# Five joints of a vision tower: the first loads, low halves in the patches, attention's first tile, activation tables, the experts' first images, and the last block

## The chip, the cores and the metric

The kernel runs on one core of a Trainium2 chip. The metric is the device time of one launch in microseconds (us). Five engines work beside each other, each through its own program in order: PE (matmuls), DVE (VectorE), ACT (ScalarE), POOL (GpSimd) and SP (which only starts DMAs). ACT and POOL start DMAs too. Engines wait for each other on semaphores.

## The reference

Sixty-four images of 128 x 128 in three channels are cut into patches of 16 x 16, so that there are 64 tokens for each, 4096 in all, of width D = 192.

```python
x = einsum('bchpwq,dcpq->bhwd', patches, patch_w) + patch_b
x = layernorm(x, ln_g, ln_b) + sinusoidal_pe(N, D)
identity = x
x = ff(x)                     # gelu(y @ ff1_w + ff1_b) @ ff2_w + ff2_b, width 768
x = sparse_attn(x) + identity # windows of 64 tokens, 12 heads of 16
x = x + ff(x)
h = layernorm(x + attn(x))    # 12 heads over the 64 tokens of an image
scores = softmax(mean(h) @ Wg.T)          # 3 experts, top 1
out = scores[top] * (gelu(h @ W1[top] + b1[top]) @ W2[top] + b2[top])
h = layernorm(h + out)
```

## The kernel before

All products are of fp32 quality: each operand is split in a high part (a cast) and a low part (the operand less its high part), and PE adds three products. So every stage has, beside its matmuls, a cast (mostly ACT's) and a subtraction (mostly DVE's) for each tile of data and each weight. A tile is 512 tokens; there are 8.

The program is two halves, each one block in which every engine has its own written order of stages; between and behind them `clear` makes all engines meet, clears the semaphores and makes them meet again. The first half is `patch_stage`, `ff_stage` (ff1) and `att_stage` (at1); the second `ff_stage` (ff2), `att_stage` (at2, with a layernorm), `route_stage` and `moe_stage`. Between stages the state goes through DRAM. `tiles` and `blocks` call a `body(t, u)` for each tile, u being the buffer; first and last are written out, the others a loop.

**Patches.** SP loads a tile `raw` (six chunks of 512 columns, 1.5 MB), then the weights `wraw`, constants, and tile 1 (L173 to L189). ACT casts `xh` in three pieces of two chunks (L234), then `wh` (L261). Of the three low pieces `xl`, DVE makes two (L269) and POOL the third (L203). PE waits for the weights' low half (L318) and then embeds: for each of four blocks of 128 tokens six chunks by three matmuls of 192 columns, 72 matmuls a tile (L339 to L341). DVE adds the bias (L274), takes the statistics, POOL the power -0.5 (L209), DVE normalises (L288, L294), PE transposes (L350), ACT and DVE take the high and low half out (L299, L303), POOL stores (L215). On DVE, a `body(t)` is split(t+1), normalize(t), finish(t-1); on PE it is embed(t+1), transposes(t).

**Attention.** In each tile PE projects queries, keys (`ks`) and values. Keys and queries have to stand in other partitions for the scores, each head in its own, and this is done by DMAs: `place_k` (L835, 32 KB each) and `place_q` (L842, 128 KB each), 40 K and 10 Q a tile at full count. For tile 0, SP issues 16 K and 4 Q, POOL 8 K and 2 Q; for the later ones SP issues 24 K and 6 Q. Values are brought into blocks by copies of ACT and POOL (`place_values`, L827 and L938), in two parts v = 0 and 1; for tile 0 both stand ahead of the loop of slots. In a slot of the loop PE makes scores (L1232 to L1241), ACT the exponential (L1046), POOL its low half (L957), PE turns it and multiplies it by the values (L1298).

**Experts.** `route_stage` ends in 35 steps of DVE that make lists of images by expert. `moe_stage` takes ten blocks of eight images by these lists; an image is 48 KB and its address is read from the list. SP and ACT load images (L1525), SP the weights (L1548, L1554); POOL has the power (L1585) and stores (L1531); after the last block SP stores four of its eight halves (L1531) and POOL four.

ACT holds one table of functions at a time: a function that isn't in it needs an `ACT_TABLE_LOAD`, which stands in front of the instruction that uses it.

## Time and profile before

| | us |
|---|---|
| median of 3 runs | 1040.35 (1039.79 to 1044.24) |
| the profiled execution's own time | 1042.75 |
| its span, first to last instruction | 1041.1 |
| PE busy | 874.6 (84%) |
| DVE busy | 695.9 (67%) |
| ACT busy | 556.2 (53%) |
| POOL busy | 379.7 (36%) |
| mean of PE's granted clock | 0.926 of full |

A row of the timeline gives the start, the duration, the engine (with a q: its queue of DMA issues), the line, the operation and its tensors; in brackets the engine's idle time before it and who ended that. "x2" is two instructions in a run, whose duration is that of both.

### The profile page before, as it was taken

How to read it: one execution, taken by the hardware profiler on the slowest of the kernel's cores; microseconds unless marked ns; L12 is line 12 of the kernel's file. 1: busy time of each engine (PE TensorE's matmuls, PEld its weight loads, DVE VectorE, ACT ScalarE, POOL GpSimd, SP SyncE). 2: the span in 40 equal slices, each digit the busy share in tenths (PEclk: the TensorE clock that was granted, in tenths of full speed). 3: DMA queues.
4: the chain of work that ended last, by engine and by line, in shares of the span. 5: the costliest groups of instructions: out<-in, count | busy, mean ns of one | idle time of the engine just before them, and what ended most of it. 6: DMA issues, size and time to landing. Idle time of an engine off the chain costs nothing.

```text
span 1041.1 us, 21962 instructions
## 1 busy us (share of the span) xinstructions
PE 874.6 (84%) x7066; PEld 760.4 (73%) x7066; DVE 695.9 (67%) x1615; ACT 556.2 (53%) x926; POOL 379.7 (36%) x398
## 2 busy tenths in 40 slices
PE   4897999966999999729999859999999638999980
PEld 4897788855877788617887748999988527888870
DVE  3999766643666666516887627788888525888882
ACT  3432544445887778605455446777777116655520
POOL 2334100033455555500232245666677200333332
PEclk9899999997999999969999979999999559999995
DMA  7364577556455554225666655455541036766721
GB/s 282 146 229 177 207 264 272 181 160 165 102 156 153 152 154 116 92 93 167 240 237 243 213 146 137 113 144 156 149 115 48 28 99 244 256 215 229 259 77 26
DMA packets 113610, 172.85 MB, mean 166 GB/s; under 512 B 61952, under 2 KB 71744, under 8 KB 108544
## 3 DMA queue, kind: packets, MB, share of 16 engines
q1 hardware_dynamic: 92288, 119.75, 36.3%
q0 software_dynamic: 11328, 33.11, 9.3%
q10 hardware_dynamic: 9920, 19.07, 6.0%
q8 instruction: 39, 0.64, 0.3%
q14 instruction: 35, 0.29, 0.1%
HBM read 94.21 MB, written 40.85 MB: 130 GB/s over the span
## 4 chain that ended last, share of the span: by engine, by line
PE 22%; issue 15%; POOL 5%; DMA 3%; DVE 3%; ACT 3%; SPq 2%; POOLq 2%; DVEq 0%; ACTq 0%
PE at_po L1298 3%; POOL out L1531 2%; DMA ff_x<-x 2%; SPq L835 2%; POOLq L1519 2%; PE at_sc L1232 1%; PE at_pt L1278 1%; POOL ff_el L530 1%; POOL mo_rstd L1585 1%; PE at_sc L1241 1%; PE at_sc L1234 1%; PE at_sc L1233 1%; PE ff_hid L85 1%; PE ff_hid L86 1%; PE ff_hid L87 1%
## 5 line engine op out<-in xcount | busy, mean ns | idle before, releaser
L957 POOL TENSOR_TENSOR at_el<-at_ee,at_eh 128x768 f16<-128x768 f32 x64 | 105.6, 1649 | 155.0 <-ACT at_eh L1049 85.3
L569 ACT ACTIVATE ff_g<-ff_hid,ff_bias 128x512 f32<-128x512 f32 x96 | 65.8, 689 | 109.8 <-PE ff_hid L89 109.7
L1129 DVE TENSOR_REDUCE at_mx<-at_sc 128x12 fp32r<-128x768 f32 x64 | 61.3, 958 | 38.9 <-PE at_sc L1234 37.5
L617 DVE TENSOR_TENSOR ff_gl<-ff_g,ff_gh 128x512 fp32r<-128x512 f32 x96 | 82.3, 858 | 3.3
L615 DVE CAST ff_gh<-ff_g 128x512 fp32r<-128x512 f32 x96 | 45.2, 471 | 58.3 <-ACT ff_g L569 56.7
L1298 PE MATMUL at_po<-all_vb,at_et 128*128 128x68 bf16 x1920 | 72.4, 196 | 13.6 <-DVE at_ot L1137 7.0
L1232 PE MATMUL at_sc<-all_kb,all_q 128*128 128x256 f32 x192 | 60.4, 315 | 27.7 <-DMA all_q<-at_ks 20.3
L1298 PEld LDWEIGHTS at_po<-all_vb,at_et 128*128 128x128 f16 x1920 | 65.3, 98 | 24.0 <-issue 21.0
L938 POOL TENSOR_TENSOR all_vb<-at_vt,at_one 64x576 bf16<-64x576 bf16 x64 | 73.0, 1141 | 5.0 <-ACT at_vt L1012 2.5
L339 PE MATMUL pe_emb<-pe_wh,pe_xh 128*128 128x192 f32 x192 | 56.8, 296 | 20.3 <-DVE pe_wl L318 14.4
L1046 ACT ACTIVATE at_ee<-at_sc 128x768 f32<-128x768 f32 x64 | 51.9, 811 | 36.9 <-PE at_sc L1241 36.6
L1620 ACT ACTIVATE mo_g<-mo_hid,mo_w 128x512 f32<-128x512 f32 x60 | 41.1, 685 | 55.7 <-PE mo_hid L89 37.7
L1720 PE MATMUL mo_acc<-mo_w,mo_gh 128*128 128x384 f32 x240 | 70.1, 363 | 0.2 <-DVE mo_ya L1659 0.2
L1531 POOL DMA_DIRECT2D out<-mo_out x76 | 40.6, 534 | 59.1 <-issue 47.7
L1721 PE MATMUL mo_acc<-mo_w,mo_gl 128*128 128x192 f32 x240 | 60.6, 253 | 0.0
L1232 PEld LDWEIGHTS at_sc<-all_kb,all_q 128*128 128x128 f32 x192 | 37.3, 194 | 31.8 <-issue 21.8
L340 PE MATMUL pe_emb<-pe_wl,pe_xh 128*128 128x192 f32 x192 | 55.9, 291 | 0.0
L341 PE MATMUL pe_emb<-pe_wh,pe_xl 128*128 128x192 f32 x192 | 55.8, 291 | 0.0
L339 PEld LDWEIGHTS pe_emb<-pe_wh,pe_xh 128*128 128x128 f32 x192 | 40.1, 209 | 21.1 <-DVE pe_wl L318 14.4
L1234 PE MATMUL at_sc<-all_kb,all_q 128*128 128x256 f32 x192 | 55.3, 288 | 0.0
L1233 PE MATMUL at_sc<-all_kb,all_q 128*128 128x256 f32 x192 | 55.3, 288 | 0.0
L1049 ACT CAST at_eh<-at_ee 128x768 f16<-128x768 f32 x64 | 53.3, 832 | 2.0
(278 smaller groups left out, 2881.4 us busy)
## 6 DMA issues: line engine op xcount, KB each, us to landing
mo_w<-expert_first SPq DMA_DIRECT2D x10, 1539.0 KB, 6.2
mo_w<-expert_second SPq DMA_DIRECT2D x10, 1248.0 KB, 8.5
pe_raw<-patches SPq DMA_DIRECT2D x8, 1536.0 KB, 6.5
ff_x<-x SPq DMA_DIRECT2D x16, 768.0 KB, 6.7
all_kb<-at_ks SPq DMA_DIRECT2D x368, 32.0 KB, 2.1
all_q<-at_ks SPq DMA_DIRECT2D x92, 128.0 KB, 3.2
at_res<-x ACTq DMA_DIRECT2D x12, 768.0 KB, 8.5
x<-pe_out POOLq DMA_DIRECT2D x8, 768.0 KB, 3.9
```

Of the source, the lines that this page charges most:

```text
L339: nc.tensor.matmul(o, h, w0, start=c == 0, stop=False)
L569: nc.scalar.activation(g[:, n % HB], hid[n % HB][:], ACT.Gelu_apprx_tanh, bias=bias[:, f:f + 1]).then_inc(s_g, 1)
L617: nc.vector.tensor_tensor(gl[:, n % RING], g[:, n % HB], gh[:, n % RING].bitcast(F32), ALU.subtract).then_inc(s_gl, 1)
L938: return lambda dst, src: nc.gpsimd.tensor_tensor(dst, src, ones, ALU.mult)
L957: nc.gpsimd.tensor_tensor(el[:, j % 2], ee[:, j % 2], eh[:, j % 2], ALU.subtract).then_inc(s_el, 1)
L1129: nc.vector.tensor_reduce(mx[:], s3, AX.X, ALU.max).then_inc(s_mx, 1)
L1232: nc.tensor.matmul(o_, qh, kh, start=g != 1, stop=False, skip_group_check=True)
L1233: nc.tensor.matmul(o_, qh, kl, start=False, stop=False, skip_group_check=True)
L1234: last = nc.tensor.matmul(o_, ql, kh, start=False, stop=True, skip_group_check=True)
L1298: last = nc.tensor.matmul(o_, et[:, j % 2, e, P * hp:P * hp + P], vb[:, uu, :, 3 * jj + v, hp], start=k == 0, stop=k == len(terms) - 1)
L1531: eng.dma_start(out_d[bass.ds(rows, TOK), :], out[TOK * i:TOK * i + TOK, u, j]).then_inc(sem, 16)
L1720: nc.tensor.matmul(o, h, both, start=f == 0, stop=False, skip_group_check=True)
```

## The change

1. Patches, start: SP loads the weights first and then tile 0 in three pieces with a semaphore each; ACT casts the weights first, DVE makes their low half first. The constants are waited for at the first transposes and no longer before the first embedding.
2. Patches, every tile: the third low piece too is DVE's; POOL subtracts nothing.
3. A one-column activation on `warm` brings the table for the feed-forward's gelu, the exponential and the experts' gelu in at an earlier place of ACT's order.
4. Attention's first tile: SP issues 4 Q and 6 K, ACT 10 K, POOL 8 K and 2 Q as before. The second part of tile 0's values moves into the loop's slots.
5. Experts' start: the lists are waited for up to step 33 of 35, and SP loads two images, then the first weights, then two images.
6. End: the last block's variance, power and write are in two halves of two images' pairs; the stores of the last two blocks are eight on SP and eight on ACT, none on POOL; `clear(second_half)` is gone.

```diff
-        sp.dma_start(raw[:, 0], patches[0]).then_inc(s_ld[0], 16)
         sp.dma_start(wraw[:], w_patch).then_inc(s_w, 16)
+        for k in range(PC // 2):
+            sp.dma_start(raw[:, 0, 2 * k:2 * k + 2], patches[0][:, 2 * k:2 * k + 2]).then_inc(s_first[k], 16)
...
-        def split(t, u):
-
-            need(pool, s_emb, BLK * (t - 1))
-            for k, c in enumerate(range(OWN, PC, 2)):
-                pool.wait_ge(s_hi, PC // 2 * t + c // 2 + 1)
-                nc.gpsimd.tensor_tensor(xl[:, u, c:c + 2], raw[:, u, c:c + 2], xh[:, u, c:c + 2].bitcast(F32),
-                                        ALU.subtract).then_inc(s_lo_pool, 1)
...
+        act.wait_ge(s_w, 16)
+        nc.scalar.copy(warm[:], wraw[:, 0:1])
+        nc.scalar.copy(wh[:], wraw[:]).then_inc(s_wh, 1)
         split(0, 0)
-        act.wait_ge(s_w, 16)
-        nc.scalar.copy(wh[:], wraw[:]).then_inc(s_wh, 1)
...
-            for k, c in enumerate(range(0, OWN, 2)):
+            for k, c in enumerate(range(0, PC, 2)):
...
-        split(0, 0)
         dve.wait_ge(s_wh, 1)
         nc.vector.tensor_tensor(wl[:], wraw[:], wh[:].bitcast(F32), ALU.subtract).then_inc(s_wl, 1)
+        split(0, 0)
...
-        pe.wait_ge(s_const, 48)
...
         def transpose(t, u):
+            if isinstance(t, int) and t == 0:
+                pe.wait_ge(s_const, 48)
...
+        nc.scalar.activation(warm[:], warm[:], ACT.Gelu_apprx_tanh)
...
-        place_first(0, 0)
-        place_rest(0, 0)
+        made(0, 1)
+        place_q(sp, 0, 1, 0, 0, s_pl[1])
+        place_q(sp, 0, 1, 1, TOK, s_pl[1])
+        place_k(sp, 0, 0, 0, 0, s_pl[0], range(3))
...
-        for v in range(2):
-            second_rest(0, v)
-            await_values(pool, 0, v)
-            for i in range(2):
-                place_own(None, 0, 0, v, i)
+        second_rest(0, 0)
+        await_values(pool, 0, 0)
+        for i in range(2):
+            place_own(None, 0, 0, 0, i)
...
-            value_first(0, v)
-            value_second(0, v)
-            value_third(0, v)
-            place_other(0, v, 0)
+        project(0, 0, 2)
+        act.wait_ge(s_qkl, 1)
+        place_k(act, 0, 0, 1, TOK, s_pl[0])
+        place_k(act, 0, 0, 0, 0, s_pl[0], range(3, 4))
+        value_first(0, 0)
+        value_second(0, 0)
+        value_third(0, 0)
+        place_other(0, 0, 0)
         project(1, 1, 0)
+        nc.scalar.activation(warm[:], warm[:], ACT.Exp)
         tiles(act, lambda t, u: [slot(t, u, j) for j in range(BLK)], NT, 2)
...
-        eng.wait_ge(s_d, STEPS)
+        eng.wait_ge(s_d, STEPS - 2)
...
-        load1(0, 0)
         sp.wait_ge(given[0], 16 * IMGS // 4)
         sp.wait_ge(given[1], 16 * IMGS // 4)
-        for s in range(GRP // 2):
+        for s in range(GRP // 4):
+            load_image(sp, 0, 0, s)
+        load1(0, 0)
+        for s in range(GRP // 4, GRP // 2):
             load_image(sp, 0, 0, s)
         blocks(sp, body)
 
...
-        for j in range(BLK):
-            store_image(sp, NB - 1, (NB - 1) % 2, j, 1, s_end)
-        sp.wait_ge(s_end, 16 * BLK)
+        for p in (NB - 2, NB - 1):
+            for j in range(BLK):
+                store_image(sp, p, p % 2, j, 0, s_end)
+        sp.wait_ge(s_end, 16 * 2 * BLK)
...
-            pool.wait_ge(s_ve, p + 1)
-            nc.gpsimd.tensor_tensor(rstd[:], ve[:], half[:], ALU.pow).then_inc(s_rt, 1)
-            for j in range(BLK):
-                for i in range(1 if ended(b) else 2):
-                    store_image(pool, p, u, j, i, s_st[u])
+            for k, at in enumerate(pairs(b)):
+                pool.wait_ge(s_ve, p + 1 + k)
+                nc.gpsimd.tensor_tensor(rstd[:, at], ve[:, at], half[:, at], ALU.pow).then_inc(s_rt, 1)
+            if not final(b):
+                for j in range(BLK):
+                    for i in range(2):
+                        store_image(pool, p, u, j, i, s_st[u])
...
+        for p in (NB - 2, NB - 1):
+            for j in range(BLK):
+                store_image(act, p, p % 2, j, 1, s_enda)
+        act.wait_ge(s_enda, 16 * 2 * BLK)
...
+            def variance(k, at):
+                dve.wait_ge(s_ag, BLK * b + at.stop)
+                nc.vector.tensor_scalar(ve[:, at], mv[:, at, 1], EPS, None, ALU.add).then_inc(s_ve, 1)
+
+            def write(k, at):
+                dve.wait_ge(s_rt, b + 1 + k)
+                need(dve, s_st[u], 8 * GRP * (b - u))
+                for j in range(at.start, at.stop):
+                    nc.vector.tensor_scalar(out[:, u, j], yb[:, j], mv[:, j, 0:1], rstd[:, j:j + 1], ALU.subtract,
+                                            ALU.mult).then_inc(s_o, 1)
...
+                if last and j == BLK - 1:
+                    write(0, parts[0])
+                if last and j == BLK // 2 - 1:
+                    variance(0, parts[0])
+            variance(len(parts) - 1, parts[-1])
+            write(len(parts) - 1, parts[-1])
...
-    clear(second_half)
```

DVE's program, from its start (`pe_wl` is the weights' low half, `pe_xl` a piece of a tile's). Before:

```order
L269 TENSOR_TENSOR pe_xl<-pe_raw,pe_xh 128x1024 x2
L318 TENSOR_TENSOR pe_wl<-pe_wraw,pe_wh 128x1152
L320 TENSOR_TENSOR pe_cst<-pe_cst,pe_lnb 128x192
L269 TENSOR_TENSOR pe_xl<-pe_raw,pe_xh 128x1024 x2
L274 TENSOR_TENSOR pe_y<-pe_emb,pe_cst 128x768
L278 BN_STATS pe_st<-pe_y 128x6 x4
L281 MEMSET pe_mark 128x1
```

and after:

```order
L307 TENSOR_TENSOR pe_wl<-pe_wraw,pe_wh 128x1152
L259 TENSOR_TENSOR pe_xl<-pe_raw,pe_xh 128x1024 x3
L310 TENSOR_TENSOR pe_cst<-pe_cst,pe_lnb 128x192
L259 TENSOR_TENSOR pe_xl<-pe_raw,pe_xh 128x1024 x3
L264 TENSOR_TENSOR pe_y<-pe_emb,pe_cst 128x768
L268 BN_STATS pe_st<-pe_y 128x6 x4
L271 MEMSET pe_mark 128x1
```

The weights' low half has moved in front of the pieces, and a pair has become three, here as in every tile.

ACT's program at the head of the first attention (`at_ks` are projected keys or queries, `at_vt` and `at_vr` parts of the values, `all_vb` the placed ones). Before:

```order
L995 ACTIVATE at_ks<-at_pq,at_cols 128x2x256
L1078 CAST at_idr<-at_idraw 128x256
L1079 CAST at_idh<-at_idf 128x128
L1080 ACTIVATE at_neg<-at_idf 128x128
L1004 CAST at_vt<-at_pv 128x2x192
L1008 CAST at_vt<-at_vr 128x2x192
L1012 CAST at_vt<-at_vr 128x2x192
L827 COPY all_vb<-at_vt 64x36x16 x2
L1004 CAST at_vt<-at_pv 128x2x192
L1008 CAST at_vt<-at_vr 128x2x192
L1012 CAST at_vt<-at_vr 128x2x192
L827 COPY all_vb<-at_vt 64x36x16 x2
L995 ACTIVATE at_ks<-at_pq,at_cols 128x2x256 x2
```

and after:

```order
L1068 CAST at_idr<-at_idraw 128x256
L1069 CAST at_idh<-at_idf 128x128
L1070 ACTIVATE at_neg<-at_idf 128x128
L985 ACTIVATE at_ks<-at_pq,at_cols 128x2x256
L825 DMA all_kb<-at_ks 16x512 x10
L994 CAST at_vt<-at_pv 128x2x192
L998 CAST at_vt<-at_vr 128x2x192
L1002 CAST at_vt<-at_vr 128x2x192
L817 COPY all_vb<-at_vt 64x36x16 x2
L985 ACTIVATE at_ks<-at_pq,at_cols 128x2x256
L1080 ACT_TABLE_LOAD
L1080 ACTIVATE all_warm<-all_warm 128x1
```

One of two chains of values has gone behind the first exponential, ten DMAs stand ahead of the other, and the table is loaded a projection earlier.

POOL's program, the end (`mo_rstd` is the power). Before, the last store of block 8, the power of block 9 and the first stores of it:

```order
L1531 DMA out<-mo_out 64x192
L1585 TENSOR_TENSOR mo_rstd<-mo_ve,mo_half 128x4
L1519 TENSOR_LOAD all_lists
L1519 ISA x2
L1531 ISA
L1531 DMA out<-mo_out 64x192
```

and after, from the last store in the loop:

```order
L1528 ISA
L1528 DMA out<-mo_out 64x192
L1496 REGISTER_ALU
L1496 COMPARE_AND_BRANCH
L1586 TENSOR_TENSOR mo_rstd<-mo_ve,mo_half 128x4
L1586 TENSOR_TENSOR mo_rstd<-mo_ve,mo_half 128x2 x2
```

Eight stores in front of the last power, and four behind it, are gone from POOL; the power is there once for block 8 and in two halves for block 9.

## Rows read from the trace of the kernel before

**Rows 1.** Timeline at the start: start us, us, instruction, idle before and its releaser.
```profile
7.50 2.94 ACT L234 CAST pe_xh<-pe_raw 128x1024 fp32r<-128x1024 f32 x3 [5.30 <-DMA pe_raw<-patches]
...
10.34 1.15 ACT L261 CAST pe_wh<-pe_wraw 128x1152 fp32r<-128x1152 f32 x1
...
11.52 2.83 DVE L318 TENSOR_TENSOR pe_wl<-pe_wraw,pe_wh 128x1152 fp32r<-128x1152 f32 x1 [0.59 <-ACT pe_wh L261]
...
14.40 0.53 PE L339 MATMUL pe_emb<-pe_wh,pe_xh 128*128 128x192 f32 x1 [14.40 <-DVE pe_wl L318]
...
25.12 0.96 DVE L274 TENSOR_TENSOR pe_y<-pe_emb,pe_cst 128x768 f32<-128x768 f32 x1 [7.83 <-PE pe_emb L341]
```

**Rows 2.** Timeline of DVE, POOL and PE in the tiles of patches.
```profile
41.76 5.18 DVE L269 TENSOR_TENSOR pe_xl<-pe_raw,pe_xh 128x1024 fp32r<-128x1024 f32 x2
...
43.44 2.41 POOL L203 TENSOR_TENSOR pe_xl<-pe_raw,pe_xh 128x1024 fp32r<-128x1024 f32 x1
...
46.97 0.96 DVE L274 TENSOR_TENSOR pe_y<-pe_emb,pe_cst 128x768 f32<-128x768 f32 x1
...
46.99 0.53 PE L339 MATMUL pe_emb<-pe_wh,pe_xh 128*128 128x192 f32 x1 [2.88 <-DVE pe_xl L269]
...
53.92 2.36 DVE L269 TENSOR_TENSOR pe_xl<-pe_raw,pe_xh 128x1024 fp32r<-128x1024 f32 x2
...
98.63 0.96 DVE L274 TENSOR_TENSOR pe_y<-pe_emb,pe_cst 128x768 f32<-128x768 f32 x1 [0.76 <-PE pe_emb L341]
...
105.51 1.94 PE L350 MATMUL pe_tr<-pe_ident,pe_x 128*128 128x128 f32 x8 [6.05 <-DVE pe_out L303]
```

**Rows 3.** Timeline of ACT, PE and SP at the head of the first attention.
```profile
223.95 0.69 ACT L995 ACTIVATE at_ks<-at_pq,at_cols 128x512 fp32r<-128x512 f32 x1 [1.93 <-PE at_pq L89]
...
234.12 0.47 ACT L1004 CAST at_vt<-at_pv 128x384 bf16<-128x384 f32 x1
...
238.73 0.69 ACT L995 ACTIVATE at_ks<-at_pq,at_cols 128x512 fp32r<-128x512 f32 x1
...
239.17 0.55 PE L1232 MATMUL at_sc<-all_kb,all_q 128*128 128x256 f32 x1 [10.27 <-DMA all_q<-at_ks]
...
240.23 10.08 SPq L835 DMA_DIRECT2D all_kb<-at_ks  x16
...
262.33 0.35 PE L1232 MATMUL at_sc<-all_kb,all_q 128*128 128x256 f32 x1 [0.86 <-DMA all_q<-at_ks]
```

**Rows 4.** Chain of waits at the second attention: start us, us, what.
```profile
631.93 1.96 DMA all_kb<-at_ks
```

**Rows 5.** Timeline of SP and ACT at the experts' start.
```profile
842.14 14.63 SPq L1525 DMA_DIRECT2D mo_xt<-h  x12
...
849.20 0.40 ACT L1600 COPY mo_xt<-mo_xt 128x256 f32<-128x256 f32 x1 [18.58 <-DMA mo_xt<-h]
...
856.47 1.28 ACT L1620 ACT_TABLE_LOAD   x1 [3.67 <-PE mo_hid L89]
```

**Rows 6.** Windows, the end: us, busy us by engine, PE clock, DMA share, GB/s.
```profile
1029.40:1041.10 11.70, 0.00 (x0) 0.00 (x0) 0.00 (x0) 0.00 (x0) 0.00 (x0) 0.50 0.00 0
```

**Rows 7.** Windows in the patches, and in the first attention's placing.
```profile
34.00:43.20 9.20, 9.11 (x83) 8.94 (x81) 8.92 (x24) 4.05 (x7) 1.73 (x2) 1.00 0.47 174
...
47.00:57.80 10.80, 10.80 (x69) 10.80 (x70) 9.00 (x24) 0.43 (x2) 4.31 (x3) 0.70 0.57 212
...
234.00:236.00 2.00, 0.00 (x0) 0.00 (x0) 0.56 (x1) 1.09 (x3) 1.31 (x3) 0.50 0.28 61
```

**Rows 8.** Timeline of DVE and POOL at the end.
```profile
1019.49 0.17 DVE L1669 TENSOR_SCALAR mo_ve<-mo_mv 128x4 f32<-128x4 f32 x1
...
1021.19 1.04 POOL L1585 TENSOR_TENSOR mo_rstd<-mo_ve,mo_half 128x4 f32<-128x4 f32 x1
...
1026.78 0.53 POOL L1531 DMA_DIRECT2D out<-mo_out  x1 [0.62 <-issue]
```

**Rows 9.** Timeline of POOL between the two halves.
```profile
461.83 0.09 POOL L522 MEMSET ff_el<- 1x1 f32 x1 [6.24 <-POOLq L1849]
```

More of the change, by code:

```diff
@@ L217, in body @@
         def body(t, u):
-            if not (isinstance(t, int) and t >= NT - 1):
-                split(t + 1, 1 - u)
             if not (isinstance(t, int) and t == NT):
@@ L827, in place_values, with place_k @@
         copy(dst, src).then_inc(sem, 1)
-    def place_k(eng, u, b, g, r, sem):
-        for hh in range(4):
+    def place_k(eng, u, b, g, r, sem, heads=range(4)):
+        for hh in heads:
             for i in range(2):
@@ L1071, in slot @@
                 value_first(t + 1, 0)
-            if j == 0 and not (isinstance(t, int) and not 1 <= t < NT):
+            if j == 0 and not (isinstance(t, int) and t >= NT):
                 value_first(t, 1)
-        for j in range(3):
+        for j in range(2):
             project(0, 0, j)
@@ L1179, in vector @@
             project(0, 0, j)
-        for v in range(2):
-            rest(0, v)
+        rest(0, 0)
         project(1, 1, 0)
@@ L1329, in tensor @@
         pe.wait_ge(s_wl, WCH)
-        for v in range(2):
-            values(0, 0, v)
+        values(0, 0, 0)
         project(1, 1, 0)
@@ L1455, in route_stage, with moe_stage @@
     return Stage(sync, None, scalar, vector, tensor), listed
-def moe_stage(nc, sems, stored, given, listed, hidden, lists, weights, first, second, ident_d, out_d):
+def moe_stage(nc, sems, stored, given, listed, warm, hidden, lists, weights, first, second, ident_d, out_d):
     UN = 4
@@ L1635, in scalar @@
             load_image(act, 0, 0, s)
+        nc.scalar.activation(warm[:], warm[:], ACT.Gelu)
         duplicate(0, 0)
```

74 lines of the change are left out of this document (34 added, 40 removed).

## The prediction

> **What bounds the kernel now.** I read the page's shares of busy time first: PE is busy 84% of the span, DVE 67%, ACT 53%, POOL 36%, so PE bounds the whole and an edit pays only where PE stands idle. Then the slices, which show where that is: the first slice, the patch stage, the heads of both attentions, the start of the experts and the end. Then the timeline of each such place, engine by engine, for what ends PE's wait, then the windows for clock and DMA share, and the chain of waits in the second attention.
>
> At the start PE does nothing for 14.40 us, and the last thing before it is the low half of the weights on DVE [rows 1]. Inside the patch stage DVE sets the pace: its additions L274 come 25.12, ..., 98.63, that is 10.50 us apart over seven tiles (98.63 less 25.12), and PE waits for its subtractions [rows 1, 2]. In attention PE waits 10.27 us for SP's placing of tile 0, and again at 262.33 for tile 1 [rows 3]; the chain of the second attention ends the same placing with a DMA at 631.93 [rows 4]. At the experts ACT waits for images, and PE for ACT [rows 5]. At the end nothing is busy and nothing moves for 11.7 us [rows 6].
>
> **Patches: start.** Before, the order is patches (landed 7.50), ACT's casts 2.94, weights' cast 1.15, DVE 2.83 for the low half beside POOL [rows 1]. The bytes stay the same and are only sorted: the weights are 0.59 MB beside the 1.57 MB of a tile of patches (128 x 1152 and 128 x 3072 of 4 bytes). Alone in front I have them landed at about 4.9, between 3 (their share of the 7.50) and 7.5 (all that lands together). Then wh 1.15 to 6.1, the low half of the weights on DVE 1.4 alone (L318 took 2.83 beside POOL's subtraction, and a pair of L269 5.18 in place of 2.36 when POOL has its own [rows 2]) to 7.5, low half of the first piece 1.2 to 8.7. PE starts at about 8.9. The third piece lands at about 9.2, and with its cast (a third of 2.94) and subtraction (half of 2.36) is ready at 11.4, about when PE wants it. From PE's start to L274 it was 10.72 [rows 1], so L274 comes at about 20.1 instead of 25.12: 5.0 gained. Bounds: 3 (weights landed with the pieces) to 6.
>
> **Patches: tiles.** A DVE tile is now the work that is not splitting plus three subtractions. From L274 at 46.97 to the next pair of subtractions at 53.92 are 6.95 us; three at 1.18 make 3.54; together 10.5. Before, a pair took 2.36 alone and 5.18 beside POOL's [rows 2] (two more such pairs at 4.92). So the old tiles were 9.3 or about 12, and the new ones are all 10.5. The first tile has no finish (1.4 less): 9.1. Five at 10.5, and the last, without a split, 6.95: L274 of tile 7 at 20.1 + 9.1 + 52.5 + 6.95 = 88.65. The last transposes stood 6.88 behind it (105.51 against 98.63), now 95.5: **10.0 gained in the stage**, of which 5.0 from the start and 5.0 from tiles. That is 12 of waits (7.9 in the three pairs, the rest DVE beside POOL in the first tile and DVE's waits for PE) against six added subtractions, 7.1. What hides PE: embedding and transposes of a tile take 9.2 of the 10.5 us at the full clock [rows 7]. 1.3 us are idle in each tile, and that is the weak point: after PE had waited 2.88 before 46.99 [rows 2] the granted clock was at its lower level, 1.2 GHz, for most of 47.0 to 57.8, mean 0.70 [rows 7]. But the new idle comes in pieces of about 0.3 to 0.5, one ahead of each subtraction's matmuls, and one fall of the old length, 6.8 us at half speed, costs 3.4. The slack takes that: an embedding starts with its first piece, 6.95 + 1.18 = 8.1 after the L274 two tiles before its own, takes 8.1 and 1.1 of these waits, and is wanted at 21.0, so 3.7 are left. So no term for it. Bounds of the stage: gain 4 to 12.
>
> **Attention's first tile, twice.** SP now issues 10 instead of 20, ACT 10 new ones, POOL its 10 as before. At SP's 0.63 us each (10.08 for 16 [rows 3]) SP is done 6 to 7 us earlier. ACT's ten, at that price 6.5, follow its row at 223.95 and end at 231.1; they stand in front of its first value chain, which waits for POOL's own placing till then anyhow. Of two value chains of 4.6 us (234.12 to 238.73) only one is left ahead. ACT then reaches L995 of the next projection at 231.1 + 4.6 = 235.7 in place of 238.73 [rows 3], and DVE's low half lets SP start tile 1 at 237.2 in place of 240.23. PE itself could begin tile 0 at 233.7 in place of 239.17, 5.5 earlier, but tile 1 is 30 issues on SP alone, 22.1 us from the first to PE's start on it (240.23 to 262.33). That becomes the gate, and gives back 2.4: tile 1's scores at 259.2, **3.1 gained**. The same sum in the second attention, where the chain already runs through SP's issues to 631.93 [rows 4]: **3.2**. What is late next is that very tile 1, which isn't split. The second value chain that moves into slot 0 lands on ACT and POOL, which are idle there behind PE. The exp table (1.28) goes from in front of the first exp to a place where ACT waits; in the sum it lies behind the gate. Bounds for each: 0 to 5.5.
>
> DMA stood at 0.28 of its capacity while SP alone was placing [rows 7], so the queue of issues is the limit and not the transfers. Against this stands a sentence of the Trainium skill, DMA: Bandwidth & Descriptors, Issuing engines are not separate DMA queues: concurrent issue saves only the sequencer's time, which it calls usually small beside the DMA. By that rule attention would gain nearly nothing; by the row it gains the issue time. I go by the row and keep the rule as a rival.
>
> **Tables for Gelu in the two feed-forward stages.** PE is busy on both sides of these loads; 0 (bounds 0 to 0.5 each).
>
> **Experts' start.** `listed` is let go 0.43 earlier. SP's images 2 and 3 keep their place, at 1.22 us an issue (14.63 for 12), since w1 only moves into the middle; w1 comes 2.4 later and is wanted at 853.9. ACT waits for images until 849.20; the table's 1.28 at 856.47 [rows 5] stood in front of the first gelu while PE had one more chunk to do, of which about 0.6 reached PE. **0.8** (−2 if w1 is late, to 2).
>
> **End.** The last power starts at 1021.19, right behind eight stores of POOL's, though its operand was there at 1019.66 [rows 8]. Now no stores are ahead. The first half's power comes at about 1016; the second half's variance, behind the extra write of 0.6, at 1020.1, power to 1021.0, write to 1021.7. SP and ACT each issue their last two by 1023.5 (before: POOL by 1027.31 [rows 8]), landed, at the median of 1.9 for such a store, at 1025.4. Then the exit. Before, the last store landed at about 1029.2 and 11.7 us of nothing followed [rows 6]. In the first half the way from POOL's last issue to the next instruction is 6.24 us, landing included, with the same barriers and clearing [rows 9]. So barriers and clearing are the small part (0 to 2.9; I take 1.2, now gone) and the large part differs between halves as POOL's count of DMAs does: 34 in the first, 126 in the second, counted from its program. I take it as POOL's own exit, which starts when POOL has no more work. POOL is free at 1021.1 where it was 1029.2: 8.1, and 1.2: **9.3**. The wait itself stays at about 10 and ends last, at 1031.8. Bounds: 5.0 (it starts only when the last store has landed, 3.8 + 1.2) to 15 (it is gone).
>
> **Sum.** 10.0 + 3.1 + 3.2 + 0 + 0.8 + 9.3 = 26.4. The profiled run took 1042.75 (span 1041.1 and 1.65 around it), so 1016.3; the median of the runs is 2.4 below it, so **1014**. Below 0.5%, 5.2 us, I call it the same.
>
> **Rivals.**
> 1. The exit is short: with few DMAs outstanding on POOL the empty stretch goes. For it, the first half's is 6.2 in all; against it, before the last one all had landed as well and it lasted. End 5.7 earlier: 1008. 15%.
> 2. PE's clock eats the tiles: with idle in every tile it is low in most, and the tiles take 11.2 or more, or the start is bound by the transfers. Stage gains 4 to 5: 1019.5. For it, the 0.70 after one wait; against it, the slack of 3.7. 12%.
> 3. Three queues collide: the residual loads, two of 768 KB, now go out while others place, and issues get slower by as much as they are spread. Gain 0 to 1 in each attention: 1019. Against it the 0.28 above. 10%. This is also what the rule of the Trainium skill named above would give.
> 4. The exit counts from the last landing, or ACT's own first DMAs lengthen something there: 1018. 6%.
> 5. Slower: the clock stays at 1.2 GHz through whole embeddings. PE's matmuls of 192 columns then come 0.21 apart (in the first tile, at the slow rate), 72 make 15.3, and with 1.9 of transposes a tile is 17.3, 6.8 above DVE's. Four such tiles eat the gain of 26; seven give 1040 − 16.4 + 44 = 1068. For it, every tile now has PE waiting at its head; against it, the clock rose again within the tile. 3%.
> 6. A tile 0 that isn't gated by tile 1, up to 2.4 more gained in each attention: 1009. 4%.
>
> The forecast has 50%, its own range 1011 to 1017. The range 1006 to 1021 leaves out the slower rival and the tails of the others. Faster by over 0.5% is every case but the fifth and bad tails: 0.95, same 0.02, slower 0.03.
>
> **What would show it.** PE's first row at 8.9; L259 never above 1.2 each, L274 rows 10.5 apart; last transposes at about 95.5. In both attentions the placing of tile 0 by SP, ACT and POOL ends within about a microsecond, and PE's next wait there is for tile 1. The last DMA of SP and ACT lands well before the end, with an empty stretch of some 6 us behind it. Wrong would be: the first PE row after 10.5; clock below 0.9 over the patches; a DMA of ACT above 1 us; an empty end of under 2 or over 9 us.

## The result and the profile after

| | before | after |
|---|---|---|
| median, us | 1040.07 (1038.57 to 1044.24, 4 runs) | 1025.34 (1023.12 to 1031.07, 4 runs) |
| the profiled execution's own time | 1042.75 | 1025.66 |
| its span | 1041.1 | 1023.8 |
| mean of PE's granted clock | 0.926 | 0.932 |

The ratio is 0.986, with a 95% interval of 0.9811 to 0.991: the change takes 14.7 us off, between 9.4 and 19.7. The sign was forecast and the size was not: 26.4 us were expected, and 1025.34 lies 4.3 us above the range. The two profiled executions are 17.1 us apart.

The most useful reading is that of marks: the same event on PE in both traces, and how much earlier it comes after the change. Where that number grows, the change gains; where it shrinks, something gives back. The entry of an attention is here its first projection of values (L96); its slots are counted from 0, four to a tile; a block of the experts is marked by its first product with the gelu's low half.

| mark | before | after | earlier by |
|---|---|---|---|
| PE's first row | 14.40 | 8.88 | 5.5 |
| first matmul of ff1 | 107.10 | 96.87 | 10.2 |
| entry of at1 | 223.75 | 213.65 | 10.1 |
| scores of tile 0, at1 | 239.17 | 224.65 | 14.5 |
| scores of tile 1, at1 | 262.33 | 250.69 | 11.6 |
| slot 8, at1 | 286.49 | 276.42 | 10.1 |
| entry of at2 | 594.76 | 583.28 | 11.5 |
| scores of tile 1, at2 | 633.88 | 622.83 | 11.1 |
| slot 8, at2 | 659.05 | 649.51 | 9.5 |
| route_stage | 829.20 | 818.51 | 10.7 |
| experts' first transposes | 849.75 | 840.56 | 9.2 |
| experts' block 3 | 922.68 | 912.56 | 10.1 |
| experts' block 4 | 937.68 | 932.61 | 5.1 |
| PE's last row | 1010.60 | 1005.50 | 5.1 |
| the last instruction | 1041.07 | 1023.76 | 17.3 |

So the patches gave 10.2, both attentions about nothing, the experts took 5 away at one single place, between blocks 3 and 4, and the end gave 12.2.

**Patches.** The timeline of ACT, DVE and PE at the start, where [rows 1] had the first embedding at 14.40:

```profile
5.06 1.15 ACT L250 CAST pe_wh<-pe_wraw 128x1152 fp32r<-128x1152 f32 x1
6.24 1.36 DVE L307 TENSOR_TENSOR pe_wl<-pe_wraw,pe_wh 128x1152 fp32r<-128x1152 f32 x1 [6.24 <-ACT pe_wh L250]
8.88 0.50 PE L326 MATMUL pe_emb<-pe_wh,pe_xh 128*128 128x192 f32 x1 [8.88 <-DVE pe_xl L259]
20.30 0.96 DVE L264 TENSOR_TENSOR pe_y<-pe_emb,pe_cst 128x768 f32<-128x768 f32 x1 [1.54 <-PE pe_emb L328]
```

And DVE in two of the tiles, which answers to the pairs of [rows 2]:

```profile
46.42 3.50 DVE L259 TENSOR_TENSOR pe_xl<-pe_raw,pe_xh 128x1024 fp32r<-128x1024 f32 x3
49.95 0.96 DVE L264 TENSOR_TENSOR pe_y<-pe_emb,pe_cst 128x768 f32<-128x768 f32 x1
56.91 3.50 DVE L259 TENSOR_TENSOR pe_xl<-pe_raw,pe_xh 128x1024 fp32r<-128x1024 f32 x3
60.44 0.96 DVE L264 TENSOR_TENSOR pe_y<-pe_emb,pe_cst 128x768 f32<-128x768 f32 x1
```

The weights' low half took 1.36 where it had taken 2.83. Three subtractions take 3.50 together, none waits, and L264 comes 10.49 later each time. PE's granted clock is 0.99 from 8.9 to 95.3, where it was 0.92 over the stage before.

**First attention.** The timeline of the queues and of PE, against [rows 3]:

```profile
212.78 3.90 SPq L832 DMA_DIRECT2D all_q<-at_ks  x4
213.89 7.97 ACTq L825 DMA_DIRECT2D all_kb<-at_ks  x10
216.72 5.36 SPq L825 DMA_DIRECT2D all_kb<-at_ks  x6
224.65 0.55 PE L1225 MATMUL at_sc<-all_kb,all_q 128*128 128x256 f32 x1 [7.19 <-DMA all_kb<-at_ks]
227.97 10.07 SPq L825 DMA_DIRECT2D all_kb<-at_ks  x16
250.69 0.55 PE L1225 MATMUL at_sc<-all_kb,all_q 128*128 128x256 f32 x1 [1.97 <-DMA all_kb<-at_ks]
```

Both queues end at 222 and PE starts tile 0 14.5 us earlier than before. While the three engines issue (212.8 to 222.1) the DMA engines are busy to a share of 0.92. But tile 1's placing starts at 227.97 (12.3 earlier, of which 10.1 is the head start), and PE stands 1.97 at it. Right behind that wait, the windows of the same 3.4 us of work, first after and then before (columns as in [rows 6]):

```profile
250.70:254.10 3.40, 3.40 (x14) 3.17 (x15) 0.99 (x2) 0.62 (x2) 2.12 (x3) 0.50 0.23 52
```

```profile
262.40:265.80 3.40, 3.40 (x29) 2.98 (x30) 2.05 (x6) 2.24 (x5) 2.44 (x2) 1.00 0.23 52
```

PE is busy throughout in both, but does 14 matmuls in one and 29 in the other: the granted clock is 0.50, the level of 1.2 GHz, after a wait of 1.97, and 1.00 after the wait of 0.86 in [rows 3].

**Second attention.** SP, POOL, PE, and a window at the end of tile 0's placing:

```profile
589.50 1.42 POOL L832 DMA_DIRECT2D all_q<-at_ks  x2
590.12 1.42 SPq L902 DMA_DIRECT2D at_res<-x  x2
597.28 0.55 PE L1225 MATMUL at_sc<-all_kb,all_q 128*128 128x256 f32 x1 [10.66 <-DMA all_q<-at_ks]
622.83 0.55 PE L1225 MATMUL at_sc<-all_kb,all_q 128*128 128x256 f32 x1 [2.81 <-DMA all_kb<-at_ks]
```

```profile
593.00:595.00 2.00, 0.00 (x0) 0.00 (x0) 0.00 (x0) 1.17 (x2) 1.38 (x2) 0.50 1.00 339
```

The last small DMAs of Q are issued by 590.92, and PE waits for one of them until 597.28. In between all DMA engines are busy (share 1.00): the two residual loads of 768 KB were issued at 590.12, at the same time.

**Experts' loop.** SP, ACT and PE between blocks 3 and 4:

```profile
908.42 0.33 SPq L1551 DMA_DIRECT2D mo_w<-expert_second  x1
918.48 9.86 SPq L1522 DMA_DIRECT2D mo_xt<-h  x8
929.99 0.40 ACT L1602 COPY mo_xt<-mo_xt 128x256 f32<-128x256 f32 x1 [4.15 <-DMA mo_xt<-h]
930.52 1.97 PE L1725 MATMUL mo_tr<-mo_idf,mo_xt 128*128 128x128 f32 x8 [3.85 <-ACT mo_xt L1602]
```

The same two SP rows before:

```profile
918.71 0.34 SPq L1554 DMA_DIRECT2D mo_w<-expert_second  x1
921.82 9.79 SPq L1525 DMA_DIRECT2D mo_xt<-h  x8
```

Between the two rows lie 9.7 us after and 2.8 before, and SP waits for no semaphore there. The trace's records of SP's own instructions show where the time is: from the branch that jumps back to the loop's start to the next instruction are 5.60 us (0.26 before), and 0.7 behind it come 2.97 more (1.45). The images are late by that, ACT waits for them, and PE for ACT. The DMA view of the gap, 908.9 to 914.5, has two queues (transfers, MB, share of the 16 DMA engines):

```profile
q1 hardware_dynamic: 202, 2.12, 93.4%
q14 instruction: 1, 0.01, 0.3%
```

The first is data; the second is a piece of program, 8 KB, which starts at 912.94. The same view of the kernel before, 919.2 to 921.9, has q1 alone.

**End.** POOL, DVE, the last stores, and the window behind them, against [rows 6, 8]:

```profile
1004.65 11.84 SPq L1528 DMA_DIRECT2D out<-mo_out  x8
1009.25 0.70 POOL L1586 TENSOR_TENSOR mo_rstd<-mo_ve,mo_half 128x2 f32<-128x2 f32 x1 [5.20 <-DVE mo_ve L1665]
1013.48 0.70 POOL L1586 TENSOR_TENSOR mo_rstd<-mo_ve,mo_half 128x2 f32<-128x2 f32 x1 [3.52 <-DVE mo_ve L1665]
1014.21 0.67 DVE L1671 TENSOR_SCALAR mo_out<-mo_yb,mo_mv,mo_rstd 128x192 f32<-128x192 f32 x2 [0.81 <-POOL mo_rstd L1586]
```

```profile
1019.40:1023.80 4.40, 0.00 (x0) 0.00 (x0) 0.00 (x0) 0.00 (x0) 0.00 (x0) 0.50 0.00 0
```

The empty stretch is 4.4 us where it was 11.7. POOL's last power ends at 1014.2. What follows on POOL, its exit, is one record, a DRAIN at the end of the block, from 1013.66 for 9.91 us (before from 1028.99 for 10.36).

### The profile page after: what moved, and what is told of

Read it like the earlier page. It is cut to its first block, busy times and chain, and to the rows that moved or that the text cites. A ratio compares the mean times of both kernels' runs of the same rounds, so it can differ in the third digit from the quotient of the medians.

```text
span 1023.8 us, 21951 instructions
## 1 busy us (share of the span) xinstructions
PE 876.8 (86%) x7066; PEld 761.6 (74%) x7066; DVE 694.3 (68%) x1624; ACT 557.8 (54%) x932; POOL 351.7 (34%) x379
## 4 chain that ended last, share of the span: by engine, by line
PE 20%; issue 15%; POOL 5%; DVE 4%; DMA 4%; ACT 3%; SPq 2%; POOLq 2%; ACTq 1%; DVEq 0%
PE at_po L1291 2%; DMA ff_x<-x 2%; POOL out L1528 2%; SPq L825 2%; PE at_pt L1271 1%; POOLq L1516 1%; PE at_sc L1225 1%; POOL ff_el L519 1%; POOL mo_rstd L1586 1%; DMA all_kb<-at_ks 1%; PE at_sc L1234 1%; PE ff_hid L85 1%; PE at_sc L1227 1%; PE at_sc L1226 1%; DMA h<-at_out 1%
## 5 line engine op out<-in xcount | busy, mean ns | idle before, releaser
L605 DVE CAST ff_gh<-ff_g 128x512 fp32r<-128x512 f32 x96 | 48.4, 504 | 57.7 <-ACT ff_g L559 57.5
L607 DVE TENSOR_TENSOR ff_gl<-ff_g,ff_gh 128x512 fp32r<-128x512 f32 x96 | 79.6, 829 | 3.3
L326 PE MATMUL pe_emb<-pe_wh,pe_xh 128*128 128x192 f32 x192 | 55.4, 288 | 11.2 <-DVE pe_xl L259 10.6
L85 PE MATMUL ff_hid<-ff_x,ff_wh 128*128 128x512 f32 x96 | 39.0, 406 | 17.8 <-DVE ff_wh L432 16.8
L1705 DVE TENSOR_TENSOR mo_gl<-mo_g,mo_gh 128x512 fp32r<-128x512 f32 x60 | 38.8, 687 | 20.8 <-ACT mo_gh L1627 20.8
```

What stands on the lines that cost most here:

```text
L326: nc.tensor.matmul(o, h, w0, start=c == 0, stop=False)
L607: nc.vector.tensor_tensor(gl[:, n % RING], g[:, n % HB], gh[:, n % RING].bitcast(F32), ALU.subtract).then_inc(s_gl, 1)
```

## The experiments

Each ratio is to the kernel before on the same chip. The first two sets were timed in three rounds, the last in five. In the expectations, theory A is the one that stands behind the kernel's edit, B its rival. Medians of before were 1042.72, 1041.55 and 1041.63 us.

| kernel | median, us | ratio, 95% |
|---|---|---|
| a1_again | 1027.92 | 0.9848 (0.9791 to 0.9904) |
| a2_att_as_before | 1025.72 | 0.9839 (0.9791 to 0.9888) |
| a3_root_on_act | 1021.68 | 0.9788 (0.9740 to 0.9836) |
| a4_images_then_w1 | 1022.40 | 0.9802 (0.9756 to 0.9849) |
| b1_loop_moved | 1021.93 | 0.9797 (0.9749 to 0.9844) |
| b2_all | 1007.89 | 0.9676 (0.9640 to 0.9712) |
| b3_att_tweaks | 1018.44 | 0.9772 (0.9741 to 0.9803) |
| b4_before_moved | 1044.89 | 1.0044 (1.0020 to 1.0068) |
| d1_att_new | 1022.93 | 0.9801 (0.9767 to 0.9835) |
| d2_att_old | 1025.12 | 0.9828 (0.9795 to 0.9861) |
| d3_clear_kept | 1024.38 | 0.9823 (0.9790 to 0.9857) |
| d4_third_on_pool | 1027.73 | 0.9844 (0.9808 to 0.9880) |

**a1_again: is the loss between blocks 3 and 4 an accident of one execution?** No edit.

> The changed kernel once more, unaltered. Its trace showed SP idle for 5.6 us at its jump back to the start of the experts' loop (908.93 to 914.54), and PE 3.85 us later for it. Theory A (where the loop stands in SP's program): the jump costs 5 to 6 us again, PE's block there is 20 us long instead of 15, time 1025. Theory B (chance of this execution): the jump takes 0.3 us as in the kernel before, and the profiled run is at 1019 to 1021. The median ratio to the kernel before stays 0.984 to 0.988 in A.

The loss is there again: 20.3 us from block 3 to 4 in place of 15.0, with 5.79 us at SP's jump. It is a property of the program.

**a2_att_as_before: what is the attention edit worth?** The placing, the values and the order of the first tile as before, all else as after.

```
-        made(0, 1)
-        place_q(sp, 0, 1, 0, 0, s_pl[1])
-        place_q(sp, 0, 1, 1, TOK, s_pl[1])
-        place_k(sp, 0, 0, 0, 0, s_pl[0], range(3))
+        place_first(0, 0)
+        place_rest(0, 0)
...
-        place_k(act, 0, 0, 1, TOK, s_pl[0])
-        place_k(act, 0, 0, 0, 0, s_pl[0], range(3, 4))
```

> The changed kernel with attention's first tile placed and its values made as before, in both attentions; everything else as changed. Theory A (the gain at tile 0 is given back at tile 1, where PE waits for SP's placing and its clock falls): within 2 us of the changed kernel, scores of the sixth slot as far from the stage's start as before. Theory B (the joint gains the 6.3 us forecast and the loss is elsewhere): 5 to 7 us slower than the changed kernel, 1031. Theory C (it costs): 1 to 3 us faster than the changed kernel, from the second attention.

The time was as good as with the edit, which looked like "worth nothing". The trace says otherwise: the loss between blocks 3 and 4 is gone (the jump takes 0.26). This kernel has 20 more instructions on SP ahead of the experts' loop, so two things were changed at once. In the attention itself it does worse than after: 11.6 ahead at the entry of at1, 7.1 at slot 8. Its row at tile 1:

```profile
252.74 0.55 PE L1223 MATMUL at_sc<-all_kb,all_q 128*128 128x256 f32 x1 [5.11 <-DMA all_kb<-at_ks]
```

The old order waits 5.11 here and not the 0.86 of [rows 3]. About half of the difference is PE's: its first slots had run at a higher clock (mean 0.92 over 230 to 236, against 0.77 over 242 to 248 before), and slot 3 starts 1.7 us sooner after the entry. The other half is SP's: tile 1's placing starts as far from the entry as before (16.6 us, 16.5) but takes 21.9 us from its first issue to its last in place of 20.0. By slot 8 the two attentions lose 4.6 and 0.4 against the kernel before, with the very placing that the kernel before has.

**a3_root_on_act: does POOL's exit run from POOL's last work?** For the last block ACT takes the root and DVE its reciprocal, in place of POOL's power.

```
-            for k, at in enumerate(pairs(b)):
-                pool.wait_ge(s_ve, p + 1 + k)
-                nc.gpsimd.tensor_tensor(rstd[:, at], ve[:, at], half[:, at], ALU.pow)...
+            nc.scalar.activation(root[:, at], ve[:, at], ACT.Sqrt).then_inc(s_sq, 1)
...
+                    nc.vector.reciprocal(rstd[:, at], root[:, at]).then_inc(s_rc, 1)
```

> The changed kernel, but the last block's power -0.5 is ACT's square root and DVE's reciprocal, so that POOL has nothing to do after block 8's power at about 1004. Theory A (the empty end is POOL's own exit of some 10 us, which starts when POOL has no more work, whatever the others do): POOL's exit ends at about 1014, the last stores of SP and ACT land at 1017.5 and set the end; 5 to 6 us faster than the changed kernel. Theory B (the wait starts with the last store or belongs to the end of the launch): the empty stretch stays 5 to 6 us behind the last landing, within 1 us of the changed kernel.

POOL's last row, SP's last stores and the end:

```profile
1006.36 1.04 POOL L1588 TENSOR_TENSOR mo_rstd<-mo_ve,mo_half 128x4 f32<-128x4 f32 x1 [2.17 <-DVE mo_ve L1672]
1008.00 11.69 SPq L1530 DMA_DIRECT2D out<-mo_out  x8
```

```profile
1019.00:1021.70 2.70, 0.00 (x0) 0.00 (x0) 0.00 (x0) 0.00 (x0) 0.00 (x0) 0.50 0.30 73
```

POOL's exit takes 10.27 us by its record, but from 1006.54, so it is over before the stores have landed (share 0.30 in the window). From PE's last row to the end are 13.0 us in place of 18.3. The exit is a fixed piece of about ten microseconds that starts when POOL is free, as theory A had it; with POOL free early it costs nothing.

**a4_images_then_w1: why did the experts' start gain nothing?** All four first images ahead of w1.

```
-        for s in range(GRP // 4):
+        for s in range(GRP // 2):
             load_image(sp, 0, 0, s)
         load1(0, 0)
-        for s in range(GRP // 4, GRP // 2):
-            load_image(sp, 0, 0, s)
```

> The changed kernel, but SP loads all four of its first images before the first expert's weights. In the changed kernel images 2 and 3 stand behind the 1.5 MB of weights and ACT waits until 840.02. Theory A (they queue behind the weights' bytes): ACT starts 2.5 to 3.5 us earlier, the weights come 2.5 us later and just in time, and the kernel is 1 to 3 us faster than the changed one. Theory B (they are late by the issue of the addresses alone): ACT starts 0 to 0.5 us earlier, no difference in time.

```profile
832.55 4.29 SPq L1522 DMA_DIRECT2D mo_xt<-h  x4
838.73 0.41 ACT L1600 COPY mo_xt<-mo_xt 128x256 f32<-128x256 f32 x1 [0.28 <-DMA mo_xt<-h]
```

ACT has its images 6.2 us behind SP's first of them. After the change it was 10.3 (829.76 to 840.02): images 2 and 3 stood behind the 1.5 MB of w1. From route_stage to block 0 this kernel gains 2.4 on before, the change lost 0.6: 3.0 for one order of issues.

**b1_loop_moved: is it the position of SP's loop?** Forty waits that are long fulfilled, 20 instructions in the program, ahead of `listed` on SP.

```
+        for _ in range(40):
+            sp.wait_ge(s_id, 16)
         listed(sp)
```

> The changed kernel with 20 more instructions in SP's program ahead of the experts' loop (waits on a semaphore long reached), which moves that loop from instruction 626 to 646, where it stood in the kernel before and in the kernel with attention as before; its jump back stands 288 behind. Theory A (what the jump costs depends on where the loop lies in SP's program): SP's jump takes 0.3 us and no longer 5.6, block 4 to 5 is 15 us, 4 to 6 us faster than the changed kernel, 1020. Theory B (it depends on something else that the joints brought, e.g. the load on the DMA engines at that moment): the jump still takes 5 to 6 us and the time stays at 1025.

```profile
909.35 0.34 SPq L1551 DMA_DIRECT2D mo_w<-expert_second  x1
912.48 9.92 SPq L1522 DMA_DIRECT2D mo_xt<-h  x8
```

The jump takes 0.25, the two rows stand 2.8 apart as before, and the median is 1021.93: with instructions added, the medians are 3.4 and 6 us under those of the unaltered kernel (1025.34, 1027.92), though their intervals overlap; in the traces PE takes 132.6 us from block 0 to its last row in place of 138.0 and 138.3.

**b4_before_moved: the same the other way, in the kernel before.** Two hundred such waits, 100 instructions.

```
+        for _ in range(200):
+            sp.wait_ge(s_id, 16)
         listed(sp)
```

> The kernel before with 100 more instructions of that kind ahead of SP's experts' loop, so that it starts at instruction 746 and jumps back at 1034. Nothing else is changed. Theory A (with 626 slow and 646 fast, both 288 long, the loop is slow where its start and its end are further than two boundaries of 128 instructions apart: 746 and 1034 are): the jump takes 5 to 6 us in place of 0.3, and the kernel is 3 to 6 us slower than before. Theory B (no such rule): the jump takes 0.3 us and the time is that of the kernel before, within 1 us.

```profile
917.14 0.34 SPq L1554 DMA_DIRECT2D mo_w<-expert_second  x1
924.61 10.05 SPq L1525 DMA_DIRECT2D mo_xt<-h  x7
```

Now the kernel before has the stall, 6.03 us at the jump, PE loses 5.8 from block 0 to its last row, and the whole is 0.4% slower, with an interval that leaves out no change at all. It is less than the stall, because at the end POOL's stores, which are late there, catch up by 1.8.

**b3_att_tweaks: what gates tile 1?** b1 (with 80 waits, so that the loop stands at 650), with eight of tile 1's K placed by POOL under a semaphore of its own, and the residual loads moved behind SP's first K of tile 1.

```
         place_k(sp, 0, 0, 0, 0, s_pl[0], range(3))
+        place_first(1, 1)
...(residual loads)
+        place_rest(1, 1)
...
+        place_k(pool, 1, 0, 1, TOK, s_k1)
```

> The changed kernel with SP's loop moved (24 instructions), and in both attentions two edits: POOL issues 8 of tile 1's K, and SP's two residual loads go behind its first K of tile 1. Theory A (tile 1's placing on SP is the gate, and the residual loads delay the end of tile 0's placing in the second attention): PE's wait for tile 1 (1.97 and 2.81 us before) is gone or under 0.5, its clock doesn't fall there, scores of tile 0 in the second attention 2 us earlier; each attention 2 to 5 us faster, the kernel 5 to 8 us faster than the changed kernel with the loop moved, 1013 to 1016. Theory B (another engine is the gate in tile 0's slots): under 1 us in each attention, 1019 to 1021.

```profile
245.86 0.79 PE L85 MATMUL at_pq<-at_x,at_wh 128*128 128x512 f32 x1 [2.46 <-DMA at_x<-y]
592.15 0.55 PE L1237 MATMUL at_sc<-all_kb,all_q 128*128 128x256 f32 x1 [7.03 <-DMA all_kb<-at_ks]
615.16 0.79 PE L85 MATMUL at_pq<-at_x,at_wh 128*128 128x512 f32 x1 [3.67 <-DMA at_x<-x]
```

Half of it held. PE no longer waits for tile 1's placing. In at2 it starts tile 0 10.4 us behind the entry, 4.1 sooner than before; the changed kernel gained only 0.5 there. But b1, which has the residual loads in their old place, starts at 11.5, so of these 3.6 us the run itself shows 1.1. The rest is seen when the traces are laid side by side. POOL's last query is issued 7.6 to 7.8 us behind the entry in all of them. In the eight programs with this placing and the residual loads unmoved, that is sixteen first tiles, five have the first residual load at 6.7 to 7.2, ahead of it, and start tile 0 at 12.5 to 14.5. Seven have it at 8.1 to 8.7, behind it, and start at 10.8 to 11.5. The four between, 7.8 to 8.0, start at 11.4 to 14.3. With the loads moved (b3, b2) it is 10.3 to 11.2. So the bulk loads hold up tile 0 where they go out first, in either attention, and whether they do differs from trace to trace of the same placing. PE now waits for a later tile's rows, 2.46 and 3.67. From the entry to slot 8 at1 has gained 1.1 and at2 lost 1.2 against before, where b1 loses 2.1 and 1.9. The median is 3.5 under b1's, with intervals that overlap.

**d1_att_new and d2_att_old: the attention edit by itself, with SP's loop good in both.** d1 is b1 again, d2 is a2 again.

> The changed kernel with SP's experts' loop moved to instruction 646, once more, as the yardstick of this set (attention's first tile by three queues, values as changed). Expected 1020 to 1022.

> The changed kernel with attention's first tile placed and its values made as before; its loop on SP stands at 646 of itself. The same in all else as the yardstick. Theory A (attention's joint gains only what SP starts earlier with tile 1, 1 to 2 us in each attention): 2 to 4 us slower than the yardstick. Theory B (the joint gains nothing, the apparent gain was chance): within 1 us of it. Theory C (the forecast): 6.3 us slower.

1022.93 against 1025.12, and their twins in the earlier sets 1021.93 against 1025.72: 2.2 and 3.8 us, the same sign twice, with intervals that overlap. From the entry to slot 8 the trace of d1 loses 1.7 and 0.8 in the two attentions against before, that of d2 2.7 and 1.7: the edit is worth 1.9 there. The trace of b1, the same program as d1, loses 2.1 and 1.9, so one trace is good to a microsecond or two. The edit is worth about 2 to 4, not 6.3. And both kernels lose against before: with the old placing 4.3 (d2) and 5.0 (a2), with the new one 1.3 to 4.3 in eight traces.

**d3_clear_kept: the closing clear.** d1 with `clear(second_half)` at the end again.

```
+    clear(second_half)
```

> The yardstick with the clearing of the second half's semaphores at the end kept, as in the kernel before. Forecast: 1.2 us slower than the yardstick, all of it behind POOL's exit; the other view, that this clearing and its barriers are most of the empty end: 5 us or more slower.

1.45 us more by the medians, within the intervals, and 1.9 in the trace, from the end of POOL's exit to the last instruction less what stands there without it.

**d4_third_on_pool: the third low piece on POOL again.** SP's loop as in the good ones.

```
-            for k, c in enumerate(range(0, PC, 2)):
+            for k, c in enumerate(range(0, OWN, 2)):        # DVE, OWN = 4
...
+            for k, c in enumerate(range(OWN, PC, 2)):
+                nc.gpsimd.tensor_tensor(xl[:, u, c:c + 2], ...).then_inc(s_lo_pool, 1)
```

> The yardstick with the third low piece of each tile of patches on POOL again; the first loads in pieces stay. Theory A (DVE and POOL block each other in these subtractions, so that a pair takes 5 us in three tiles): L264's rows on DVE are 11 us apart in place of 10.5, the stage ends 4 to 6 us later, the kernel 4 to 6 us slower than the yardstick. Theory B (what slowed the pairs before was the order of the first loads): pairs at 2.4, stage 3 to 5 us shorter, faster than the yardstick.

DVE's rows in the tiles:

```profile
43.84 0.96 DVE L280 TENSOR_TENSOR pe_y<-pe_emb,pe_cst 128x768 f32<-128x768 f32 x1
...
50.80 2.36 DVE L275 TENSOR_TENSOR pe_xl<-pe_raw,pe_xh 128x1024 fp32r<-128x1024 f32 x2
53.19 0.96 DVE L280 TENSOR_TENSOR pe_y<-pe_emb,pe_cst 128x768 f32<-128x768 f32 x1
...
60.14 4.92 DVE L275 TENSOR_TENSOR pe_xl<-pe_raw,pe_xh 128x1024 fp32r<-128x1024 f32 x2
65.09 0.96 DVE L280 TENSOR_TENSOR pe_y<-pe_emb,pe_cst 128x768 f32<-128x768 f32 x1
```

L280 comes 9.35 and then 11.90 later: a pair of DVE's takes 2.36 alone and 4.92 beside POOL's. ff1 starts 7.0 us later than in d1 and the median is 4.8 higher.

**b2_all: everything that helped, together.** b3, a4 and a3 in one, with SP's loop in a good place; no further edit.

> All together: the changed kernel with SP's loop moved, both edits of attention, the experts' four images ahead of the weights, and ACT's root in place of POOL's last powers. If the single gains add up (loop 5, attention 4 to 8, images 2 to 3, end 5): 1004 to 1010. If they hide one another: 1012 to 1016.

1007.89 us, 3.2% under before and 17 under the change; the interval lies wholly under that of every other kernel. At PE's last row it is 18.1 us ahead of before and at the end 33.7. It lies in the range expected if the single gains add up.

## Why the prediction came out as it did

**Patches: right in every sign.** PE's first row at 8.88 (8.9 forecast), 3.50 for three subtractions, 10.49 apart (10.5), last transposes at 95.27 (95.5), 10.2 gained (10.0). d4 confirms the reason, not only the sum: what was taken away is DVE's subtraction beside POOL's. The second and the fifth rival, in which PE's clock eats it, did not occur: the clock was 0.99 over the stage.

**End: right, and a little too low.** POOL's exit was read as a wait of about 10 us that begins when POOL has no more work; it is 9.91, and a3 shows it by freeing POOL still earlier. Forecast 9.3, measured 12.2 in the trace from PE's last row on: the exit starts 10.2 earlier against that row, is 0.45 shorter, and 1.5 less stands behind it. About 2 of the 10.2 are no gain of the edit but come of PE being late in the stall while POOL is not (b1, without the stall, has 10.3 in all). The clear was taken at 1.2 and costs 1.5 to 1.9. The first and fourth rival fall: the exit doesn't go, and it doesn't wait for the last landing.

**Where it failed first: a term was missing.** The sum costed the experts at "0.8" and their loop at nothing, since no row of it was touched. But the edits ahead of it took 20 instructions out of SP's program, and that alone set a stall of 5.3 us at the jump, and 1.5 more just behind it, into one passage of the loop. PE lost 5.0 from block 0 to its end in the trace, and the medians of the same kernel without the stall are 2.4 to 6.0 lower; 2 of it came back at the end. a1, b1 and b4 together show that the position of the loop decides: the stall repeats, it goes with 20 useless instructions more, and it comes into the kernel before with 100. Of the fourteen traces five have it (5.60 to 6.03 us at the jump) and nine do not (0.25 or 0.26).

**Where it failed second: attention's 3.1 and 3.2 were mis-sized.** The step "tile 1's scores at 259.2", 3.1 gained, is the one that failed. Tile 1's first matmul came 11.6 us earlier, of which PE had 10.1 already at the entry: 1.5 by this edit in place of 3.1. By slot 8 that was gone:

- The issues got dearer when three engines issue at once. ACT's ten took 0.80 each (7.97) where 0.65 was counted from SP, and SP's queries 0.98 in place of 0.68. The prediction held the transfers to be no limit, by a share of 0.28 [rows 7]; but those were two microseconds at the placing's end, and the share was 0.76 from 222.4 to 230.0 and 0.58 from 230.0 to 237.1, so this reading was wrong. With three engines issuing it was 0.92. The placing of tile 1 began 2.2 us earlier by the edit, not 3.0, and took 20.6 from its first issue to its last where it had taken 20.0.
- In at2 the residual loads went out together with tile 0's last DMAs and held them up: PE started tile 0 14.0 us behind the entry, against 10.8 to 11.5 where they went out behind (under b3). This is the third rival's mechanism, which had been given 10%, and for the scores of tile 0 in at2 it was the right one.
- PE's wait for tile 1, 1.97 and 2.81, was followed by the lower level of the clock, which cost 1.6 us in the slot behind it in at1 (7.19 us from slot 4 to 5 where before had 5.63) and 1.5 in at2 (8.53 and 7.03). The prediction named this gate and priced only the wait.
- The sum let the attentions otherwise cost what they cost before. With the old placing in the changed kernel they cost 4.3 and 5.0 us more to slot 8 (d2, a2), by longer waits for tile 1 (3.84 to 5.11 in three of the four) and the lower level behind them. Half of one such wait has been traced above (a2); why SP's placing took longer there stays open.

The Trainium skill, DMA: Bandwidth & Descriptors, Issuing engines are not separate DMA queues, says that concurrent issue saves only the sequencer's time, which it calls usually small. Here both are to be seen. The issue time is not small: sixteen issues take 10.07 us at a DMA share of 0.30, as they took 10.08 in [rows 3], and dividing them brought tile 0's scores of at1 4.4 us forward against the entry. That the engines behind are shared shows in at2, at a share of 1.00, where they came 0.5 forward.

**Experts' start: 0.8 forecast, 0.6 lost.** The step "images 2 and 3 keep their place" was wrong. They kept it in the order of SP's issues, but their bytes came behind those of w1. a4 puts them in front and gains 3.0.

Added up, in us of the traces: patches 10.1, from the entry of at1 to slot 8 0.0, from there to the entry of at2 1.4 (1.1 of it in at1's later slots; no term of the sum, and no run separates it), at2 −0.8, start of the experts −0.6, loop −5.0, end 12.2: 17.3, against 26.4. The missing 9.1 are attention 5.7 (6.3 forecast, 0.6 measured), the stall 5.0 and the experts' start 1.4, less 2.9 that the end gave more. The rest is in the last step of the sum, which took 2.4 off since the median of before lay that far under its profiled run. After the change it lies 0.3 under it. With four executions each, 1023.12 to 1031.07 after, that is within the scatter.

**What stays open.** Why the jump stalls is known in part. In all five traces with the stall, an 8 KB piece of program starts to be moved between the branch and the next instruction, 4.0 to 4.4 us behind the branch, and the next instruction comes 1.6 to 1.7 us after that. In the nine traces without it, no piece starts between the two. Those gaps are short, so it says more that in the 11 us behind the branch there are four or five pieces in the former and none to two in the latter. The record doesn't say for which engine a piece is, and what the first four microseconds go into was not tested; the DMA engines' share over the gap was 0.92 to 0.94.

In the kernels with the stall the loop starts at instruction 626 of SP and its jump back stands at 914, and at 746 and 1034 in b4; in those without they stand at 643 to 650 and 931 to 938. A rule that fits all is blocks of 128 instructions: with the stall the jump goes back over three block boundaries (640, 768, 896; 768, 896, 1024), without it over two. Others aren't excluded, and no run varied the loop's length.

The Trainium skill, Runtime: NRT & Kernel Launch, Instruction fetch mechanics, states a mechanism of this kind: a taken branch to a target outside the two blocks held costs a fetch before the engine goes on. The traces agree so far as such a transfer stands in every stall. A price it doesn't give; the traces show 5.3 to 5.8 us more than without. The block it states is 256 instructions in 16 KB. By that an 8 KB piece is 128 instructions, an estimate, and with 256 no place of the boundaries fits all: what would stop 626 and 914 and let 646 and 934 pass would let 746 and 1034 pass as well, which did stall.

The exit of POOL took 5.33 us at the end of the first half with 34 DMAs of POOL's before it, and 5.66 in b3 and b2, which add eight there. At the end it took 9.91 or 9.92 in eight programs with 114, and 10.36 in two with 126. That speaks for its growing with their number; but it isn't all, for a3 and d4, also with 114, had 10.27 and 9.61.

## What to carry to other kernels

Place an edit's gain with marks along the whole trace, since it can be lost where nothing was edited: here code taken out ahead of a loop put a stall of 5 us into it, which twenty useless instructions took away. Look for what is late next, and price the clock behind that wait too; small urgent DMAs go out before bulk loads, not beside them. An engine whose exit takes a fixed time should do its last work early, and the work that would keep it be given to others.

## What the runs showed of the hardware

- SP's jump back took 0.25 us in some programs and 5.60 to 6.03 in others, with the same loop, and a second profile of the same program agreed (5.60 and 5.79, 0.25 and 0.25). In each of the five long ones, and in none of the nine short ones, the trace has an 8 KB transfer of instructions that starts before SP goes on (912.94 in the changed kernel, SP's next instruction at 914.54).
- POOL's exit takes 9.6 to 10.9 us at the program's end, whether its DMAs have just landed (before, 10.36) or long landed (after, 9.91), and runs beside the other engines' work.
- A wait of PE of 1.97 us was followed by some 3.4 us at 1.2 GHz, one of 0.86 by none, at the same place of the same stage. Of the 28 heads of attention traced, the nineteen where PE had waited 1.70 us or more for tile 1 ran to slot 8 at a mean clock of 0.89 to 0.95, the nine where it had waited 0.98 or less at 1.00. So a stage's time can move without an edit in it: the old attention took 4.6 us longer from its entry to slot 8 in a2 than in the kernel before, with a wait of 5.11 and the lower level behind it.
- Small DMAs issued together with two loads of 768 KB came late: PE's start on them moved from 10.8 to 11.5 us behind the entry to 12.5 to 14.5.
- An issue of `place_k` cost 0.63 us on SP alone, 0.80 on ACT and 0.89 on SP (5.36 for six) when three engines issued.
